# Routing and experts in float32: sequence pairs through DRAM, gates by quarters, up and spread as row tiles

## The edit

The routing norm's output is turned in pairs of sequences, kept in float32 and stored to DRAM (`xs_dram`); a block-diagonal router gives the logits of a pair in one product, into PSUM. The gates are made in four quarters of 32 sequences, 14 steps each, placed among the norms of later rounds; the two weights come from the tanh of half the gap between the two best logits. The experts read pairs and gates from DRAM into rings of four buffers. Up is two float32 products of 64 rows and 192 columns for each pair of experts, one per half of the partitions; spread is a float32 product of 32 rows and 384 columns, two of them side by side. The norm's output is added to `h` by a product with the identity that is summed with the one that turns the expert sum back. The high and low parts of the up and router weights, and their making in `front`, go.

```diff
...
+            loads += [(P["up"][at, :].rearrange("p (e f) -> p e f", e=NE), w1),
+                      (P["router"][at, s * NE:(s + 1) * NE], A["L0_ffn_router_w"].rearrange("e d -> d e")),
...
-                both(P["up_high"][:, :], P["up_low"][:, :], up[:, :])
-                both(P["router"][:, 0:NE], P["router"][:, NE:2 * NE], router[:, :])
...
+                def step(k, n, ins):
+                    ins.then_inc(step_done, 1)
+                    dve.wait_ge(step_done, k * STEPS + n)
+
+                def first_of_best(k, n, out):
+                    step(k, n, nc.vector.scalar_tensor_tensor(
+                        out=v3(ties), in0=v3(below), scalar=0.0,
+                        in1=P["rank"][:, :].unsqueeze(1).to_broadcast([T, QB, NE]), op0=ALU.is_ge, op1=ALU.mult))
+                    step(k, n + 1, nc.vector.tensor_reduce(rank_top[:, :], v3(ties), axis=AX_X, op=ALU.max))
+                    step(k, n + 2, nc.vector.tensor_tensor(v3(out), v3(ties), over(rank_top[:, :], NE), ALU.is_equal))
...
+                def take_top(k):
+                    at = ps_logit[k][0:T, 0:QB * NE].rearrange("p (b e) -> p b e", e=NE)
+                    dve.wait_ge(scored, (k + 1) * PER)
+                    step(k, 1, nc.vector.tensor_reduce(top[:, :], at, axis=AX_X, op=ALU.max))
+                    step(k, 2, nc.vector.tensor_tensor(v3(below), at, over(top[:, :], NE), ALU.subtract))
+                    first_of_best(k, 3, first)
+
+                def take_next(k):
+                    step(k, 6, nc.vector.scalar_tensor_tensor(out=below[:, :], in0=first[:, :], scalar=NEVER,
+                                                              in1=below[:, :], op0=ALU.mult, op1=ALU.add))
+                    step(k, GAP, nc.vector.tensor_reduce(gap[:, :], v3(below), axis=AX_X, op=ALU.max))
+                    step(k, 8, nc.vector.tensor_tensor(v3(below), v3(below), over(gap[:, :], NE), ALU.subtract))
+                    first_of_best(k, 9, second)
+
+                def weigh(k):
+                    dve.wait_ge(weighed, 2 * (k + 1))
+                    step(k, 12, nc.vector.tensor_tensor(v3(first), v3(first), over(weight[0][:, :], NE), ALU.mult))
+                    step(k, 13, nc.vector.tensor_tensor(v3(second), v3(second), over(weight[1][:, :], NE), ALU.mult))
+                    if k >= 2:
+                        dve.wait_ge(gates_turned, k - 1)
+                    step(k, 14, nc.vector.tensor_tensor(gates[k % 2][:, :].rearrange("p (e b) -> p b e", e=NE),
+                                                        v3(first), v3(second), ALU.add))
...
+                norm_sum(nc, dve, L, group(0), 0)
+                for t in range(NRG + 1):
                     if t < NRG:
-                        norm_sum(nc, dve, L, group(t), t % 2)
+                        if t >= 2:
+                            dve.wait_ge(L.normed, t - 1)
                         norm_centre(nc, dve, L, group(t), t, t % 2)
-                    if 1 <= t <= NRG:
-                        if t >= 3:
-                            dve.wait_ge(residual, t - 2)
-                        norm_scale(nc, dve, L, halves(xn[(t - 1) % 2][:, :], RB), t - 1, (t - 1) % 2)
+                    if t + 1 < NRG:
+                        norm_sum(nc, dve, L, group(t + 1), (t + 1) % 2)
+                    if t >= 6 and t % PER == 2:
+                        take_top(t // PER - 1)
+                    if t >= 6 and t % PER == 3:
+                        take_next(t // PER - 1)
+                    if t >= 6 and t % PER == 0:
+                        weigh(t // PER - 2)
                     if t < NRG:
                         norm_power(nc, dve, L, t, t % 2)
-                    if 1 <= t <= NRG:
-                        split_low(nc, dve, S, halves(xn[(t - 1) % 2][:, :], RB), t - 1, (t - 1) % 2)
-                    if t >= 2:
-                        collect(t - 2)
+                    if t >= 1:
+                        if t >= 3:
+                            dve.wait_ge(turned, t - 2)
+                        norm_scale(nc, dve, L, halves(xn[(t - 1) % 2][:, :], RB), t - 1, (t - 1) % 2)
+                take_top(NQ - 1)
+                take_next(NQ - 1)
+                weigh(NQ - 1)
...
+                def weights(k):
+                    act.wait_ge(step_done, k * STEPS + GAP)
+                    nc.scalar.activation(warp[:, :], gap[:, :], ACT.Tanh, scale=0.5).then_inc(gap_warped, 1)
+                    act.wait_ge(gap_warped, k + 1)
+                    for sign, to in ((-0.5, weight[0]), (0.5, weight[1])):
+                        nc.scalar.activation(to[:, :], warp[:, :], ACT.Identity, scale=sign,
+                                             bias=half[:, 0:1]).then_inc(weighed, 1)
...
+                def store_gates(k):
+                    sp.wait_ge(gates_copied, k + 1)
+                    for e in range(NE):
+                        sp.dma_start(P["gates"][e, k * QB * T:(k + 1) * QB * T].rearrange("(b t) -> b t", t=T),
+                                     turned_gates[k % 2][(e % 4) * QB:(e % 4 + 1) * QB, (e // 4) * T:(e // 4 + 1) * T]
+                                     ).then_inc(gates_stored[k % 2], 16)
+
+                for t in range(NRG):
+                    sp.wait_ge(copied, t + 1)
+                    sp.dma_start(P["xs_dram"][:, t * PAIRS * T:(t + 1) * PAIRS * T], xs[t % 2][:, :]
+                                 ).then_inc(stored[t % 2], 16)
+                    if t >= 7 and t % PER == 3:
+                        store_gates((t - 7) // PER)
+                store_gates(NQ - 1)
...
+                def score(t):
+                    pe.wait_ge(copied, t + 1)
+                    at = ps_logit[t // PER][0:T, (t % PER) * RB * NE:(t % PER + 1) * RB * NE].rearrange(
+                        "p (g s m e) -> p g m s e", g=RB // GB, s=2, e=NE)
+                    for m in range(PAIRS):
+                        last = nc.tensor.matmul(at[:, m // 2, m % 2], xs[t % 2][:, m * T:(m + 1) * T],
+                                                P["router"][:, :], start=True, stop=True)
+                    last.then_inc(scored, 1)
...
+                def load(g, r, edge):
+                    if at_least(edge, -2, RING):
+                        sp.wait_ge(turned_back, g - (RING - 1))
+                    sp.dma_start(x[r][:, :], P["xs_dram"][:, bass.ds(g * GH, GH)]).then_inc(x_loaded[r], 16)
+                    for k in range(CH):
+                        sp.dma_start(gate[r][k * 32:k * 32 + NE, :], P["gates"][:, bass.ds(g * GT, GT)]
+                                     ).then_inc(gate_loaded[r], 16)
...
+                def up(g, r, c, edge):
                     if c == 0:
-                        if at_least(edge, 1, 1):
-                            pe.wait_ge(copied, g)
+                        pe.wait_ge(x_loaded[r], loads_of(g, r, 1))
+                    if at_least(edge, 0, 1) or c >= 2:
+                        pe.wait_ge(activated, g * CH + (c - 1))
+                    for s in range(2):
+                        last = nc.tensor.matmul(ps_up[c % 2][:, s * 512:s * 512 + GH], P["up"][side(s), c * 128:(c + 1) * 128],
+                                                x[r][side(s), :], start=True, stop=True)
+                    last.then_inc(upped, 1)
...
+                def spread(g, r, first, edge):
+                    if first == 0:
+                        pe.wait_ge(gate_loaded[r], loads_of(g, r, CH))
+                    if at_least(edge, 0, 1) or first:
+                        pe.wait_ge(gated_ready, g * CH + first)
+                    for c in (first, first + 1):
+                        rows = slice(c * 32, (c + 1) * 32)
+                        last = nc.tensor.matmul(ps_gate[c % 2][:, 0:GT], P["sel"][rows, :], gate[r][rows, :],
+                                                start=True, stop=True)
+                    last.then_inc(gate_spread, 1)
...
+                def bias(g, r, edge):
+                    if at_least(edge, 1, 1):
+                        pe.wait_ge(copied, g)
+                    for s in range(2):
+                        nc.tensor.matmul(ps_down[side(s), 0:GH], P["down_bias"][:, :], gate[r][:, of_half(s)],
+                                         start=True, stop=False)
...
+                def down(g, q):
+                    for c in range(CH):
+                        pe.wait_ge(gated_ready, g * CH + (c + 1))
                         for s in range(2):
-                            rhs = gate[q][:, :].bitcast(F32).rearrange("p (m s t) -> p m s t", s=2, t=T)[:, :, s, :]
-                            last = nc.tensor.matmul(ps_down[s * D:(s + 1) * D, 0:GT // 2], P["down_bias"][:, :], rhs,
-                                                    start=True, stop=False)
-                        last.then_inc(biased, 1)
-                    for s in range(2):
-                        rhs = cols(gated, c).rearrange("p (m s t) -> p m s t", s=2, t=T)[:, :, s, :]
```

(151 more changed lines are left out.)

340 lines of the change are left out of this document (109 added, 231 removed).

## What the kernel has to compute

```python
h = _L0_tok_ref(x, L0_tok_W, L0_tok_b)
h = jnp.concatenate([h, txt], axis=1)
h = h + _L0_attn_ref(_layernorm(h, axis=-1), L0_attn_c)
h = h + _L0_ffn_ref(_layernorm(h, axis=-1), L0_ffn_router_w, L0_ffn_w1, L0_ffn_b1, L0_ffn_w2, L0_ffn_b2)
h = h + _L1_attn_ref(_layernorm(h, axis=-1), L1_attn_Wq, L1_attn_Wk, L1_attn_Wv, L1_attn_Wo)
h = h + _L1_ffn_ref(_layernorm(h, axis=-1), L1_ffn_W1, L1_ffn_b1, L1_ffn_Wg, L1_ffn_bg, L1_ffn_Wd, L1_ffn_bd)

def _moe(tokens, router_w, w1, b1, w2, b2):      # _L0_ffn_ref, tokens [12288, 64]
    logits = tokens @ router_w.T                 # 8 experts
    probs = jax.nn.softmax(logits, axis=-1)
    rw, re = jax.lax.top_k(probs, 2)
    rw = rw / jnp.maximum(rw.sum(-1, keepdims=True), 1e-12)
    combine = jnp.zeros((N, E)).at[jnp.arange(N)[:, None], re].set(rw)
    out = tokens
    for e in range(E):
        h = jax.nn.gelu(tokens @ w1[e] + b1[e], approximate=False)
        y = h @ w2[e] + b2[e]
        out = out + combine[:, e:e + 1] * y
    return out
```

## Where the time went without the edit

| | before |
|---|---|
| median of three runs | 990.75 us |
| the profiled execution | 990.84 us, span 989.0 us |
| PE, PEld busy | 817.9 us (83%), 588.1 us (59%) |
| DVE busy | 639.7 us (65%) |
| ACT busy | 445.8 us (45%) |
| POOL busy | 232.4 us (24%) |
| 160 to 180 us (routing rounds) | PE 12.88, DVE 18.91, ACT 8.93, POOL 13.72 us; granted clock 0.50 |
| 240 to 260 us (gates) | DVE 19.42 us, the others 0; granted clock 0.50 |
| 340 to 360 us (experts) | PE 19.42, DVE 15.53, ACT 11.35, POOL 4.59 us; granted clock 1.00 |

### Its profile

One profiled execution on the slowest core, in us unless ns is written; L12 is line 12 of the kernel. 1 busy time (PEld: TensorE's weight loads), 2 busy tenths in 40 slices (PEclk: granted clock), 3 DMA queues, 4 the chain that ended last, 5 costly groups with the idle time before them and its releaser, 6 DMA issues. The chain is left out here.

```text
span 989.0 us, 19714 instructions
## 1 busy us (share of the span) xinstructions
PE 817.9 (83%) x5464; PEld 588.1 (59%) x5464; DVE 639.7 (65%) x1476; ACT 445.8 (45%) x997; POOL 232.4 (24%) x333
## 2 busy tenths in 40 slices
PE   5992164662299999966999999999996999999996
PEld 5651163552277777742454454454444999999996
DVE  0128878996557777762555555555554777777776
ACT  0003403441155555533556556556554555555553
POOL 4105905761002222220111111111111121121222
PEclk9997575555599999986999999999998999999998
DMA  9637101121001111112222222222220011111111
GB/s 165 126 85 146 24 1 49 80 89 40 34 9 46 45 44 43 44 45 72 65 73 62 57 72 63 56 72 63 56 58 18 18 28 28 32 24 32 32 24 32
DMA packets 108962, 53.18 MB, mean 54 GB/s; under 512 B 90145, under 2 KB 105397, under 8 KB 108934
## 3 DMA queue, kind: packets, MB, share of 16 engines
q1 hardware_dynamic: 101332, 50.70, 20.9%
q10 hardware_dynamic: 7090, 2.11, 1.3%
q0 software_dynamic: 512, 0.02, 0.0%
HBM read 30.99 MB, written 15.52 MB: 47 GB/s over the span
## 5 line engine op out<-in xcount | busy, mean ns | idle before, releaser
L108 POOL TENSOR_TENSOR ln_variance<-ln_power,norm_consts 96x4 f32<-96x4 f32 (+2 forms) x88 | 26.2, 298 | 499.4 <-DVE ln_power L102 499.4
L111 POOL TENSOR_TENSOR ln_rstd<-ln_variance,norm_consts 96x4 f32<-96x4 f32 (+2 forms) x88 | 127.9, 1454 | 6.9
L1166 ACT ACTIVATE attn<-at_scores 96x768 f32<-96x768 f32 x128 | 96.4, 802 | 38.2 <-PE at_scores L1090 38.2
L919 ACT ACTIVATE hidden<-ex_up,up_bias 128x384 f32<-128x384 f32 x128 | 73.9, 579 | 74.3 <-PE ex_up L878 56.6
L1090 PE MATMUL at_scores<-xm,x_scored 64*96 64x384 f32 x512 | 99.5, 507 | 3.6 <-issue 3.0
L1204 DVE COPY xm<-at_xm 128x384 f32<-128x384 f32 x64 | 35.7, 557 | 102.0 <-PE at_xm L1076 102.0
L952 DVE TENSOR_TENSOR gated<-hidden,ex_gate 128x384 f32<-128x384 f32 x128 | 70.1, 552 | 42.2 <-ACT hidden L919 20.9
L1097 PE MATMUL at_ax<-attn,x_tokens 96*64 96x384 f32 x512 | 95.3, 493 | 0.0
L1208 DVE COPY attn_x<-at_ax 128x384 f32<-128x384 f32 x128 | 70.7, 555 | 34.6 <-PE at_ax L1097 31.2
L1372 PE MATMUL la_y<-down_low,hidden_high 128*128 128x256 f32 (+1 forms) x384 | 83.0, 298 | 0.0
L1372 PE MATMUL la_y<-down_high,hidden_high 128*128 128x256 f32 (+1 forms) x384 | 77.9, 285 | 0.4 <-DVE hidden_low L1492 0.3
(11 more groups left out here) (160 smaller groups left out, 1659.2 us busy)
## 6 DMA issues: line engine op xcount, KB each, us to landing
xs<-ln_stack SPq DMA_DIRECT2D x16, 384.0 KB, 2.6
x_projected<-xt_dram SPq DMA_DIRECT2D x64, 96.0 KB, 2.4
x_scored<-xt_dram SPq DMA_DIRECT2D x64, 96.0 KB, 2.4
image<-in_x SPq DMA_DIRECT2D x8, 441.0 KB
xn_dram<-ln_out SPq DMA_DIRECT2D x32, 96.0 KB, 1.7
xt_dram<-ln_turned SPq DMA_DIRECT2D x64, 48.0 KB, 2.0
x_tokens<-xn_dram SPq DMA_DIRECT2D x32, 96.0 KB, 2.1
h_dram<-h SPq DMA_DIRECT2D x32, 96.0 KB, 2.0
```

Of the source, the lines that this page charges most:

```text
L111: nc.gpsimd.tensor_tensor(L.rstd[q][:, :], L.variance[q][:, :], consts[0][:, 0:L.nb], ALU.pow).then_inc(L.rstd_ready, 1)
L919: nc.scalar.activation(cols(hidden, c), ps_up[c % 2][:, 0:GT], ACT.Gelu, bias=P["up_bias"][:, c:c + 1]).then_inc(activated, 1)
L1166: nc.scalar.activation(attn[b][:, :].rearrange("p (s n) -> p s n", s=2), ps_s[b % 2][0:T, :].rearrange("p (s n) -> p s n", s=2)[:, :, 0:CH ...
```

## A guess before measuring

It took TensorE to bound the experts and VectorE the routing: 990.75 - 32 (routing) - 2.5 (weight splitting) + 43 (experts) + 3.5 (warm-up) = about 1003 us, range 982 to 1020.

## On the chip

Slower: a run takes 2.2% more time than it did.

The kernel after took 1012.18 us (median of four runs, 1011.66 to 1013.17) against 990.45 us for the kernel before on the same chip (989.29 to 990.94): a ratio of 1.022, 95% interval 1.0205 to 1.0236. The change made the kernel about 22 us slower; the forecast was 1003 us, 982 to 1020.

What follows compares the result with a forecast made beforehand.

Steps and rivals of the forecast that it cites:

- The routing: Routing and gates before the experts, bound by VectorE: shorter norm rounds and gates in quarters save about 32 us.
- The weight splitting in front: Making of high and low weight parts before the routing: dropping it saves 2.5 us more.
- The warm-up: TensorE's products ahead of the experts: eight float32 products of two records each cost 3.5 us more.
- The direction and the bound: Whole kernel: slower, chance 0.69, with TensorE bounding the expert stage.
- The size of a body: One expert body of four sequences: 6.4 us against 5.06, 1.35 more, 43 us over 32 bodies.
- The mis-sized term: Expert body: about 0.45 us for weight loads laid bare at each change of tile shape.
- the first term: Expert body: 5.95 us of products, with float32 passes priced from the attention.
- turning: Expert body: the product group listed after turning back, put at 0.15 us.
- The rival that the forecast named: Experts: weight loads overlap fully, body about 5.5 us, experts lose only 15 us, kernel near 975 us; faster given 0.26.

## Looking back

### Why the forecast direction held and its size fell short

**Main cause.** The kernel became 22 us slower because each of the 32 expert bodies, in which TensorE's work stands end to end, grew from 5.06 to 6.87 us, 54.5 us over the stage, while the routing lost only 34.1 us (117.4 to 83.3). Three edits together take back 1.70 of the 1.81 us. With the gates' spread put back to float32r alone the body fell by 0.80 us and the kernel to 988.3 us; with the norm's output added to `h` by GpSimd again, and two transposes to turn the expert sum back, by 0.68 us (kernel 1001.4 us, after 10 us more in the routing); with the bias products merely moved beside the down products, whose tile shape they share, by 0.34 us (kernel 1002.5 us). With all three the body was 5.17 us, the stage 178.2 us as before the change, and the kernel took 969.7 us: what is then left of the change is its gain in the routing, 24 us, less 3 us of a longer warm-up. The first edit takes out float32 passes, the second passes and no change of shape, the third changes of shape and no work, so both kinds of cost are shown.

**The routing: right.** The forecast was 32 us less, from norm rounds of four VectorE operations of 0.7 us in place of 4.7 us, and gates in quarters of 14 steps of 0.44 us among them. Measured: 34.1 us less; a round without gate steps takes 2.7 to 3.0 us, the gate steps take 0.42 us each, and only the last quarter with its stores, 12.6 us, stands after the rounds, where a block of 33.9 us stood. Without the addition on GpSimd the norm's scale takes 0.69 us and not 1.68; putting the addition back alone cost the routing 10 us. The Trainium skill says on its page GPSIMD Engine Reference, section Specifications, that GpSimd and VectorE share SBUF interfaces and contend when VectorE has two SBUF inputs; the scale has two, and its 0.69 against 1.65 us agrees.

**The weight splitting in front: too large.** 2.5 us was forecast, 1.0 us measured. The warm-up, +3.5 us forecast, was +3.1 us (9.2 against 6.1): eight float32 products are 16 records of 512 columns like the sixteen float32r products before, but a record takes 0.85 us at the half clock of the start and 0.43 at the full clock that follows from about 237 us on, while one of float32r took 0.43 at the half clock.

**The direction and the bound: right.** TensorE set the body before and after, and every edit that took work or changes of shape from it came back in the time.

**The size of a body: the step that failed.** The forecast was 6.4 us: 5.95 us for products priced from the attention's float32 records and 0.45 us for weight loads laid bare at changes of tile shape. Measured was 6.87 us, 0.47 us or 15 us over 32 bodies more. As the start and the end of the pipeline got 3.4 us shorter, the stage grew by 54.5 us where 43 were forecast; these 11.5 us, less 2.1 us that the routing gave beyond its forecast and small terms, are the 9 us between 1003 and 1012 us.

The mis-sized term is the second. A body of the new order changes its shape nine times. Moving the bias products beside the down products took two changes out, with the work untouched, and gave 0.34 us; spreading the gates on all rows took the change between the turning back and the spread out and shortened that stretch by 0.18 us. So a change costs 0.17 to 0.18 us, and nine of them make about 1.5 us, an estimate, where 0.45 was forecast. That the body missed by 0.47 us and not by 1.1 is luck: the first term was too high by about 0.6 us. Most of that is up. It was put at 1.7 us, though the rows that it cites give 1.35 to 1.5 for 16 such records. The trace after has 0.85 us for eight records in one group and 0.53 for four, so four records take 0.32, all 16 take 1.28, and each of the three groups 0.21 us on top: 1.91 us. Of the other groups the spread was forecast at 1.45 us and took 1.69, in two groups; the bias 0.35 against 0.47, wedged between two up products; turning 0.15 against 0.31. Down, 16 records in one group, took 1.45 us against a forecast of 1.4. That nine changes cost 0.17 us each rests on the three that were removed; the other six were not varied one by one.

The Trainium skill says on the page TensorEngine Tiling (Array Packing), section Key Properties, that changing the tiling mode, not just the tile, drains TensorE. The trace agrees: the first weight load of a group of another shape starts together with its own product, while a load of the same shape starts under the product before it, 0.10 us ahead of its own (343.90 and 344.00 us). The same page says that different tiles work in parallel, and that agrees too: two float32r spread products of 384 columns took 0.37 us on 32-row tiles and 0.53 us on all rows, with the change of shape in both.

**What float32 itself cost.** For the spread, 0.80 us a body, and 0.13 us of what its float32r form saves is lost again to a wait for GELU. For up, little: two float32r products of high and low weights on all rows were replaced by two float32 products on halves of the rows, side by side, and up grew by 0.20 us, about one change of shape more; no run varied up alone. For turning back, a product with the identity in float32 takes about 0.22 us (344.00 to 344.22 us in the trace after). Four of them took 1.04 us with the change of shape, two transposes 0.35 us. The Trainium skill gives four passes for true float32 (FP8 and Floating Point Precision, section TensorE Precision Notes). For the spread 1.69 against 0.87 us was measured, which is less than that ratio, but the changes of shape are in both: with 0.20 us for each taken off, a group falls from 0.64 to 0.17 us, near four to one, an estimate.

**The rival that the forecast named** (weight loads fully hidden at the changes of shape, a body of 5.5 us, 975 us) did not come about: the body took 6.87 us, and moving the bias products alone shows the changes of shape in the time.

### What to carry to other kernels

When TensorE's work stands end to end, count the changes of tile shape in the loop as well as the passes: here 0.17 us each, as much as a whole single-pass product of 384 columns, and moving one pair of products beside others of its shape gave 10 us with the work unchanged. A residual that moves from an idle engine onto the bound one must be paid in its passes: the addition on GpSimd cost the routing 10 us, and its replacement on TensorE cost the experts 22 us. Work that waits for nobody, like the gate block, gains most by being cut and put among rounds of another chain, and such a gain should be taken apart from a change of number format in the loop that follows.

### What the runs showed of the hardware that was not expected

- A change of TensorE's tile shape costs about 0.17 us at full clock even with all operands ready; the idle time of the weight loads in front of it is no measure of that price, as it reads 0.15 to 0.55 us in this body and 0.24 us between products of one shape in the warm-up.
- Running the spread's two single-pass products side by side on 32-row tiles or one after another on all rows makes 2 us of difference in the kernel (988.3 and 990.6 us). The tiles save 0.20 us a body in the spread, and the change of shape that they bring behind the turning back takes 0.18 us back; the bodies differ by 0.02 us, and the rest of the 2 us was not placed.
- GpSimd's addition slowed VectorE operations with two tensor inputs that began while it ran. With the addition put back alone the norm's scale took 1.65 instead of 0.69 us beside it (it began 0.16 us after the addition of 1.25 us and ended 0.56 us after its end), and a gate step 1.37 instead of 0.42. An operation with two inputs that had begun 0.06 us ahead of the addition kept its 0.59 us, and the addition took 1.54 instead of 1.25 us; with gate steps in between, the same scale ran at 0.68 us.
